# Attention with projections beside it: other turns for keys, queries and the fused group in the nodes, another order and GpSimd masks in the last layer

### What does this kernel compute?

```python
xn = layernorm(x)                              # 2048 x 1024 per core
s = causal_mha(xn, 16 heads of 64)             # then y = o @ Wo + bo, layernorm
nodes = {-1: xn}
for c in range(6):                             # "nodes"
    q, k, v = (ew[c, j] * (nodes[i_j] @ We[e_j] + be[e_j]) for j in range(3))
    o = mha(q, k, v, 8 heads of 128)           # projects with Wq, Wk, Wv, Wo; no mask
    nodes[c] = act_w[c] * o + q
out = x + s * silu(layernorm(nodes[5]))
```

### What was edited?

Nodes: the bank pF now serves keys, then queries, then the fused group; each takes two or three steps (`turns`). Evictions are issued on VectorE ahead of the pair sum, squares behind it. The copy of the fused group goes from ScalarE to VectorE at the next unit's first step. Row sums follow two steps behind instead of three, and the logarithm and the reciprocal of the row sums come after steps 1 and 2 instead of both after step 2. "l": both value products stand ahead of the next scores; masks go from VectorE to GpSimd; projections come in rounds (`laps`) of two steps with four matmuls each, the norm two steps behind; queries and guards have three buffers and are made two units ahead, the second unit's in the dense section.

```diff
+    def turns(u):
+        if fused(u) is not None or makes_bias(u):
+            return (0, [3, 3, 2]), (3, [3, 3, 2]), (6, [4, 4])
+        return (0, [4, 4]), (3, [4, 4]), (6, [4, 4])
-    LQ = [[4, 4], [4, 4], [2, 2, 2, 2], [3, 3, 2]]
-    LK = [[], [(4, [4, 4])], [(6, [2, 2, 2, 2])], [(5, [3, 3, 2]), (10, [3, 3, 2])]]
+    laps = {}
+    for i, (u, p) in enumerate(secs["l"][1]):
+        _, h, qt = u
+        if qt in (1, 2) and p == 1:
+            laps[i] = ("q", ("l", h, qt + 1))
+        if h < 7 and (qt, p) in ((1, 5), (2, 5), (3, 1), (3, 5)):
+            laps[i] = ("k", ("l", h + 1, {(1, 5): 0, (2, 5): 1, (3, 1): 2, (3, 5): 3}[qt, p]))
+        if h < 7 and qt == 3 and p in (9, 13):
+            laps[i] = ("q", ("l", h + 1, (p - 9) // 4))
...
             def beside_last(i):
+                if i in laps:
+                    j = lap_starts.index(i)
...
+                        kind, key = laps[lap_starts[j - 1]]
+                        t.wait_ge(qnx.sem, qnx[key]) if kind == "q" else t.wait_ge(knx.sem, knx[key])
+                for at, kcs in ((i, range(4)), (i - 1, range(4, 8))):
+                    kind, key = laps.get(at, (None, None))
+                    if kind == "q":
+                        m = q_group(tag, key[1], key[2], pF, kcs)
...
+                kind, key = laps.get(i - 3, (None, None))
+                if kind == "q":
+                    t.wait_ge(qsq.sem, qsq[key])
+                    qnm.tell(t.matmul(pF, norm_lhs(tag), sqb[:, 0:QW], start=True, stop=True), key)
...
             def norms(i):
-                if p == 5 and after_unit(u) is not None:
-                    t.wait_ge(qsq.sem, qsq[u])
-                if p == 7:
-                    for kb in makes_k(u):
-                        t.wait_ge(ksq.sem, ksq[kb])
-                        t.wait_ge(qnx.sem, qnx[u])
+                if p == 5:
+                    for kb in makes_k(u):
+                        t.wait_ge(ksq.sem, ksq[kb])
...
+                if p == last_turn(turns(u)[1]) + 2 and nu is not None:
+                    t.wait_ge(qsq.sem, qsq[nu])
...
             if last:
                 for i in range(n + 2):
+                    if i >= 2:
+                        values(i - 2, 0)
+                        values(i - 2, 1)
                     if i + 1 < n:
                         scores(i + 1)
-                    if i >= 2:
-                        values(i - 2, 0)
                     if i < n:
                         beside_last(i)
-                    if i >= 2:
-                        values(i - 2, 1)
             else:
...
-                    if i >= 3:
-                        row_sums(i - 3)
+                    if i >= 2:
+                        row_sums(i - 2)
...
# ScalarE
+                if prev is not None and p == (3 if tag == "l" else 1):
+                    row_ln(prev)
                 if prev is not None and p == (3 if tag == "l" else 2):
-                    rows(prev)
-                if p == 7 and fused(u) is not None:
-                    gi = fused(u)
-                    s.wait_ge(fmm.sem, fmm[u])
...
-                    fev.tell(s.activation(bnc[:, b * QW:(b + 1) * QW], pF, AF.Copy), u)
+                    row_exp(prev)
# VectorE
             for i in range(n + 1):
-                if i >= 1:
-                    mask(i - 1) if tag == "l" else pair(i - 1)
+                if i < n and tag != "l":
+                    evictions(*seq[i])
+                if i >= 1 and tag != "l":
+                    pair(i - 1)
...
+                    squares(u, p)
+                    beside(u, p)
...
         def beside(u, p):
+            if p == 0 and prev is not None and fused(prev) is not None:
+                gi = fused(prev)
+                b = gi % 2
+                v.wait_ge(fmm.sem, fmm[prev])
...
+                fev.tell(v.tensor_copy(bnc[:, b * QW:(b + 1) * QW], pF), prev)
...
+            if p == last_turn(turns(u)[1]) + 2 and nu is not None:
+                q_length(u, nu)
+                guard(nu, stat[:, 0:1])
# GpSimd
+        for i, (u, p) in enumerate(secs["l"][1]):
+            if is_diag(u, p):
+                g.wait_ge(exd.sem, exd[(u, p)])
+                off = (p - 4 * u[2]) * 128
+                a = att[:, (i % 3) * 1024:(i % 3 + 1) * 1024]
+                a = a.rearrange("p (r q) -> p r q", r=2)[:, :, off:off + 128]
+                mkd.tell(g.tensor_tensor(a, a, t128.rearrange("p (r q) -> p r q", r=2), ALU.mult), (u, p))
```

More of the change, by code:

```diff
@@ L183, in makes_k, with last_turn @@
         return [(tag, h + 1, j) for j in ([[], [0], [1], [2, 3]][qt] if tag == "l" else [qt])]
+    def turns(u):
+        if fused(u) is not None or makes_bias(u):
+            return (0, [3, 3, 2]), (3, [3, 3, 2]), (6, [4, 4])
+        return (0, [4, 4]), (3, [4, 4]), (6, [4, 4])
+    def last_turn(turn):
+        return turn[0] + len(turn[1]) - 1
     def part(p, first, counts):
@@ L188, in part, with first_two @@
         return range(sum(counts[:j]), sum(counts[:j + 1])) if 0 <= j < len(counts) else range(0)
-    LQ = [[4, 4], [4, 4], [2, 2, 2, 2], [3, 3, 2]]
-    LK = [[], [(4, [4, 4])], [(6, [2, 2, 2, 2])], [(5, [3, 3, 2]), (10, [3, 3, 2])]]
+    laps = {}
[7 more added lines that the diff above has]
+            laps[i] = ("q", ("l", h + 1, (p - 9) // 4))
+    lap_starts = sorted(laps)
+    def first_two(u):
+        return secs[u[0]][0].index(u) < (2 if u[0] == "l" else 1)
     up_k = [("K", 0), ("K", 1)]
@@ L200, in build_nc @@
             dense["in"].append(("V0", tc - 2))
-    dense["in"] += [("K", 0), ("K", 1), ("q", 0), ("Kn", 0), ("Kn", 1), ("qn", 0)]
+    dense["in"] += [("K", 0), ("K", 1), ("q", 0), ("Kn", 0), ("Kn", 1), ("qn", 0), ("q", 1), ("qn", 1)]
     def node_head(c):
@@ L304, in build_nc @@
                 mkd.mark(it)
-        u0 = units[0]
-        ngd.mark(u0)
-        qsq.mark(("up", tag))
+        for i in range(2 if tag == "l" else 1):
+            ngd.mark(units[i])
+            qsq.mark(("up", tag, i))
         for i in range(2):
@@ L435, in bank3, with queries @@
         return (pO[0], pO[1], pL)[(2 * ui + r) % 3]
+    def queries(u):
+        i = secs[u[0]][0].index(u)
+        i = i % 3 if u[0] == "l" else i % 2
+        return (qh[:, 0:QW], qh[:, QW:2 * QW], ksl[:, QW:2 * QW])[i]
     def k_source(tag):
@@ L593, in scores @@
                 _, h, qt = u
-                hb, qb = h % 2, units.index(u) % 2
+                hb, q = h % 2, queries(u)
                 out = pt[i % 2]
@@ L600, in scores @@
                                      kh[r * 64:(r + 1) * 64, hb * T + p * 128:hb * T + (p + 1) * 128],
-                                     qh[r * 64:(r + 1) * 64, qb * QW + off:(qb + 1) * QW], start=True, stop=True)
+                                     q[r * 64:(r + 1) * 64, off:QW], start=True, stop=True)
                 else:
@@ L605, in scores @@
                         m = t.matmul(out[:, r * 512:(r + 1) * 512], kh[:, hb * T + kc * 128:hb * T + (kc + 1) * 128],
-                                     qh[:, qb * QW:(qb + 1) * QW], start=True, stop=True)
+                                     q, start=True, stop=True)
                 scm.tell(m, seq[i])
@@ L661, in beside_last, with norms, beside @@
             def beside_last(i):
+                if i in laps:
+                    j = lap_starts.index(i)
+                    if j == 0:
+                        wait_tile(t, last_in(sec, 3))
+                    else:
+                        kind, key = laps[lap_starts[j - 1]]
[4 more added lines that the diff above has]
+                        m = q_group(tag, key[1], key[2], pF, kcs)
+                        if at < i:
+                            qmm.tell(m, key)
+                    if kind == "k":
+                        m = k_group(tag, key[1], key[2], pF, kcs)
+                        if at < i:
+                            kmm.tell(m, key)
+                kind, key = laps.get(i - 3, (None, None))
+                if kind == "q":
+                    t.wait_ge(qsq.sem, qsq[key])
+                    qnm.tell(t.matmul(pF, norm_lhs(tag), sqb[:, 0:QW], start=True, stop=True), key)
+                if kind == "k":
+                    t.wait_ge(ksq.sem, ksq[key])
+                    knm.tell(t.matmul(pF, norm_lhs(tag), sqb[:, QW:2 * QW], start=True, stop=True), key)
+            def norms(i):
+                u, p = seq[i]
+                prev, nu = before_unit(u), after_unit(u)
+                bank = pO[(units.index(u) + 1) % 2]
+                if p == 5:
+                    for kb in makes_k(u):
+                        t.wait_ge(ksq.sem, ksq[kb])
+                        if prev is not None:
+                            t.wait_ge(ctx.sem, ctx[prev])
+                        knm.tell(t.matmul(bank, norm_lhs(tag), sqb[:, QW:2 * QW], start=True, stop=True), kb)
+                if p == last_turn(turns(u)[1]) + 2 and nu is not None:
+                    t.wait_ge(qsq.sem, qsq[nu])
+                    if prev is not None:
```

(165 more changed lines are left out.)

114 lines of the change are left out of this document (26 added, 88 removed).

### Where does the old version spend its time?

One profiled execution on the slowest core, in us unless ns is written; L12 is line 12 of the kernel. 1 busy time (PEld: TensorE's weight loads), 2 busy tenths in 40 slices (PEclk: granted clock), 3 DMA queues, 4 the chain that ended last, 5 costly groups with the idle time before them and its releaser, 6 DMA issues.

```text
span 4811.4 us, 70961 instructions; the slowest of 8 cores (4796.9 to 4811.4 us)
## 1 busy us (share of the span) xinstructions
PE 4346.8 (90%) x19973; PEld 1823.9 (38%) x19973; DVE 2206.2 (46%) x4290; ACT 2616.4 (54%) x2678; POOL 159.6 (3%) x178
## 2 busy tenths in 40 slices
PE   7877789999999999999999999989999999989983
PEld 3222234333343333443333443433433334433331
DVE  4555550455423555334454235454244553355547
ACT  3666643667615777206677026775146772067763
POOL 1000000000000000000000000000000000000003
PEclk9999999999999999999999999999999999999997
DMA  6100124002151020432021250111430213200014
GB/s 142 21 1 1 18 66 65 14 13 42 29 97 25 14 47 5 106 55 44 14 44 23 88 90 13 26 30 21 88 42 14 47 40 71 38 5 5 3 32 149
DMA packets 190877, 202.85 MB, mean 42 GB/s; under 512 B 131910, under 2 KB 132086, under 8 KB 189944
## 3 DMA queue, kind: packets, MB, share of 16 engines
q0 software_dynamic: 45520, 91.24, 12.2%
q1 hardware_dynamic: 144768, 106.98, 8.4%
q10 hardware_dynamic: 232, 0.10, 0.0%
HBM read 234.98 MB, written 54.53 MB: 60 GB/s over the span
## 4 chain that ended last, share of the span: by engine, by line
PE 70%; ACT 13%; DVE 8%; issue 7%; DMA 1%; ACTq 1%; DVEq 0%; POOL 0%; POOLq 0%
PE pt L529 13%; PE pt L605 11%; PE pt L645 10%; PE pt L505 10%; ACT att L920 9%; PE pt L658 5%; PE pt L456 5%; PE pt L448 5%; PE pt L755 3%; PE pt L536 2%; ACT lnt L889 2%; PE pt L633 2%; DVE kh L1182 1%; DVE stat L1196 1%; PE pt L599 1%
## 5 line engine op out<-in xcount | busy, mean ns | idle before, releaser
L920 ACT ACTIVATE att<-pt,negM,scal 128x1024 bf16<-128x1024 f32 x1536 | 1776.5, 1201 | 433.1 <-PE pt L605 243.9
L1217 DVE TENSOR_TENSOR prs<-att 128x512 bf16<-128x512 bf16 x1536 | 651.6, 424 | 1253.3 <-PE pt L658 839.9
L605 PE MATMUL pt<-qh,kh 128*128 128x512 bf16 x3072 | 916.1, 380 | 157.4 <-ACT att L920 155.1
L645 PE MATMUL pt<-att,slots 128*128 128x512 bf16 x3072 | 918.4, 380 | 19.6 <-issue 17.8
L658 PE MATMUL pt<-prs,ones_sq 128*128 128x512 bf16 x1536 | 580.0, 379 | 0.1
L448 PE MATMUL pt<-slots,wx 128*128 128x512 bf16 x1792 | 511.0, 391 | 6.2 <-DVE stat L1202 3.4
L605 PEld LDWEIGHTS pt<-qh,kh 128*128 128x128 bf16 x3072 | 274.7, 97 | 596.1 <-issue 333.0
L645 PEld LDWEIGHTS pt<-att,slots 128*128 128x128 bf16 x3072 | 299.5, 97 | 382.1 <-issue 69.4
L456 PE MATMUL pt<-slots,ksl 128*128 128x512 bf16 x1536 | 414.2, 378 | 0.0
L920 ACT ACTIVATE att<-pt,negM 128x1024 bf16<-128x1024 f32 (+1 forms) x320 | 308.8, 984 | 155.4 <-PE pt L633 122.6
L861 ACT ACTIVATE slots<-pt,beT 128x1024 bf16<-128x1024 f32 x56 | 62.4, 1114 | 506.1 <-PE pt L529 506.1
(11 more groups left out here) (164 smaller groups left out, 3404.1 us busy)
## 6 DMA issues: line engine op xcount, KB each, us to landing
slots<-n_sp SPq DMA_DIRECT2D x40, 512.0 KB, 14.6
wv<-fWe POOLq DMA_DIRECT2D x24, 512.0 KB, 19.5
wx<-fWq POOLq DMA_DIRECT2D x24, 512.0 KB, 11.1
wu<-fWv POOLq DMA_DIRECT2D x24, 512.0 KB, 15.8
wu<-fWo POOLq DMA_DIRECT2D x24, 512.0 KB, 12.3
n_sp<-slots SPq DMA_DIRECT2D x24, 512.0 KB, 2.7
wek_sp<-fWe POOLq DMA_DIRECT2D x5, 2048.0 KB, 27.7
wv<-fWk POOLq DMA_DIRECT2D x20, 512.0 KB, 10.4
```

The costliest lines, as they stand in the source:

```text
L605: m = t.matmul(out[:, r * 512:(r + 1) * 512], kh[:, hb * T + kc * 128:hb * T + (kc + 1) * 128], qh[:, qb * QW:(qb + 1) * QW], start=True, ...
L645: m = t.matmul(pO[ui % 2], sl(Aof[tag], kc * 1024 + h * 128, 128), a[:, r * 512:(r + 1) * 512], start=(kc == 0), stop=(kc == 15))
L920: exd.tell(s.activation(a, src, AF.Exp, bias=negM[:, ui % 2:ui % 2 + 1], scale=sc), (u, p))
L1217: prd.tell(v.tensor_tensor(prs[:, (i % 3) * QW:(i % 3 + 1) * QW], a[:, 0:QW], a[:, QW:2 * QW], ALU.add), it)
```

### What were the times without the change?

| | |
|---|---|
| time, median of 3 runs | 4965.67 us (4814.14 to 5046.62) |
| profiled execution, its own time | 4812.96 us |
| its span | 4811.4 us |
| TensorE busy (PE) | 4346.8 us, 90% |
| ScalarE (ACT) | 2616.4 us, 54% |
| VectorE (DVE) | 2206.2 us, 46% |
| GpSimd (POOL) | 159.6 us, 3% |
| attention of "l" | about 200 to 638 us of the span |

### What did the forecast say?

TensorE was taken to set the pace in the nodes, with neither engine full in the last layer. Sum: 4813 - 115 (nodes) - 40 (last layer) + 15 (masks) = 4673 us; predicted 4675 us, between 4590 and 4795.

### What happened to the run time?

Change in run time: -2.7%.

The changed kernel takes 0.9725 of the time before, 95% interval 0.9683 to 0.9767. It took 4680.8 and 4684.0 us, the kernel before 4814.1 and 4815.3 us. (In some executions of every kernel here the cores of one die ran at a lower granted clock and were some per cent longer; their times are left out throughout, and only because of them the plain medians, 4874 and 4890 us, lie so close.)

What follows compares the result with a forecast made beforehand.

Steps and rivals of the forecast that it cites:

- The direction: Whole kernel: faster by over 2% at chance 0.64, within 2% at 0.27, slower by over 2% at 0.09.
- the main mechanism: Nodes: TensorE sets the pace and idles while scores wait for late exponentials, 155.1 us in 292 waits.
- the nodes' own gain: Nodes: a little over half of 211 us of TensorE waits comes back, 115 us.
- the attention of the causal layer: Last layer: about 40 us returned by guards and projections, less 15 us for the masks.
- The fused copy: Nodes: ScalarE's stops for the fused product before copying it, 64 stops, 164.8 us, make the next exponentials start late.
- the feared loss: Nodes: later guards hold 192 first exponentials by 1.5 us, 288 us; with all masks showing, 47 us, 4937 us in total.
- No work is added there: Nodes: moving the copy, row sums, logarithm, reciprocal and key norm adds no work.
- a place where nothing precedes it: Nodes: the key norm no longer waits for the query's maximum, a TensorE wait of 56.3 us in 83 times.
- Guards two units ahead and even rounds of projections: Last layer: these return about 40 us of TensorE's waits for exponentials (57.8 us) and bank copies (20.9 us).
- the masks' move: Last layer: 128 masks on GpSimd cost 0.37 us more each, 47 us if all seen; a third let through, 15 us.
- The length of a mask: Last layer: 0.66 us on GpSimd, estimated by width from a 2.63 us product of another type; 0.29 us on VectorE.

### Why was the prediction right, and where its terms were not?

**Outcome.** 4675 us were forecast, 4681 to 4684 us measured. The direction and the main mechanism held: in the nodes TensorE lost its time to late exponentials, and the change took 130 us of that wait away (155.1 to 25.3 us). That the total came within 10 us is luck: the nodes' own gain was 46 us larger than forecast, a loss that nobody had looked for took 85 us of it, and the attention of the causal layer gave 29 us more than forecast.

**The main cause.** It is the row sums' path through ScalarE: row sums one step earlier, the logarithm and the reciprocal of them behind two different exponentials. Put alone into the kernel before, this part brings it from 4817 to 4705 us; with it taken out of the changed kernel, the time is 4787 to 4808 us, 104 to 126 us more. In the units read in the traces ScalarE's longest piece between two exponentials shrank from 2.3 to 1.7 us, and the 0.53 us that TensorE lost there went. Which of the two halves did it, the earlier row sums or the split, stays open: they were always run together.

**The fused copy was named as an equal cause, and was a small one at most.** The prediction took from ScalarE's list of waits the stop for the fused product (204.6 us in 80 stops over the whole span) as a cause of the late exponentials, beside the wait for the row sums. With the copy back on ScalarE the 201 us of stops came back and the kernel took 4690 to 4694 us, 9 us more and within the noise; the scores waited 16 us more. The step that failed: a wait of ScalarE was taken for a wait of TensorE. At the copy read in the trace before the change ScalarE stood 2.50 us and TensorE 0.26 us. The list of an engine that is off the path does not say which of its stops reach the path.

**The same holds for the feared loss.** The prediction's way to a slower kernel was: guards (the bias of a unit's exponentials) that are made later hold the first exponential of each of 192 units by 1.5 us, 288 us. ScalarE did wait for guards, 243.4 us in 159 stops, 1.53 us each, against 90.6 us in 84 before, so the size was right; but in the nodes scores waited only 25.3 us for exponentials in all. That the two score banks let TensorE run past such a stop is a reading that fits these numbers; no run changed their number.

**The nodes gave 75 us, not 115, because of a wait that the prediction did not look for.** Keys now come first in a unit. The load of their weight slice is issued behind the store of the last fused group of the head before, and that group is copied only at the start of this very unit. (With the copy on ScalarE again the stops stayed, 50.5 us, so it is the keys' new place that makes them.) They are 16 stops of 3.6 us on average, 57.9 us, and a slower clock behind 13 of them. With the load issued ahead of those stores the kernel takes 4597 to 4600 us, 85 us less. The step that failed: the prediction's "No work is added there" looked at work, not at the order on the DMA queue's issuing engine. Without this loss the nodes would have given 4178.5 - 4017.8 = 161 us, more than forecast: 106 from the row sums alone, and 55 from the rest of the change, of which the score wait (55.7 to 25.2) and the norm wait (56.0 to 40.5 us) account for 46. This last split is a comparison of traces of two kernels; beyond the copy its parts were not run apart, and the remaining 9 us have no cause shown.

**The key norm's new place moved a wait more than it removed it.** The prediction gave the key norm "a place where nothing precedes it", free of the query's maximum. It is, but the norms of key and query share a bank, so the second of them waits for the first one's maximum whichever comes first: 56.3 us before (the key norm), 40.6 after (the query norm), 83 times each.

**The last layer gave 54 us, not 25, and by another part.** Guards two units ahead and even rounds of projections were given 40 us, the masks' move minus 15. With the scores put first again and all else as changed, the stage from the first to the last value product took 506.5 us, against 512.0 before and 453.2 after. So rounds, guards and the masks' move gave 5.5 us without the value products' place ahead of the scores, and the rest needs that place, to which the prediction gave no gain; that place alone, in the kernel before, was not run. They work on finished exponentials, so they fill the time in which the scores wait for their bank, instead of queueing behind it (scores' wait 64.7 us with scores first, 17.6 after). The length of a mask was estimated well (0.66 us, from a product of another type; 0.686 measured), but the sign of its cost was wrong: with masks back on VectorE, 0.29 us each, the stage took some 7 to 11 us more, and the value products waited 27.0 us for masks instead of 15.3. In the wait read there the masks stood behind a maximum and a guard in VectorE's order, and a value product waited 1.84 us. The time of the whole kernel did not change (4679 and 4686 us, against 4681 and 4684). The Trainium skill's page "GPSIMD Engine Reference", section "Engine selection", says that GpSimd is about twice as slow as VectorE for elementwise work on two inputs and advises VectorE. This trace agrees on the size (686 against 289 ns, 2.4 times); here the length of one mask did not decide.

### What carries over to other kernels?

The list of idle times of an engine that is off the path ranks nothing. Ask of each stop whether the time to the next result that the bounding engine needs exceeds what its buffers let it run ahead; here 2.3 us in one piece cost 0.53 us in the unit read, and the same work in two pieces, of 1.7 us at most, cost nothing there. On the bounding engine, issue what is ready ahead of what waits. When a consumer is moved forward, follow its operands back through the issuing order of the DMA queue as well, for a load can stand behind an unrelated store's wait.

### What did the runs show of the hardware?

A stop of TensorE can cost more than its length. From 1500 to 1526 us the granted clock was 1.00, the 2.4 GHz level; TensorE then stood for 4.38 us, and soon behind the stop the granted clock fell to the 1.2 GHz level for a few microseconds: weight loads of successive matmuls came 0.43 us apart instead of 0.22, as at 1532.64 us, where three matmuls took 1.49 us instead of 0.81. Such a fall stood behind 13 of this core's 16 stops and took 28 us of work by the granted clock; taking the stops away (57.9 us) returned 85 us. It is not the same on every core, with the same program: behind the 16 stops the clock fell 6 to 14 times. The core with 6 falls ended after 4658.6 us, this one with 13 after 4682.5; without the stops the eight cores lie between 4591.5 and 4595.7 us. The Trainium skill, page "TensorE: Matmul & The Clock Gate", section "HAM oscillation — how this bites in real kernels", describes this pattern, a wait for a DMA after which TensorE works at half clock; the trace agrees at 13 of the 16 stops.
